# One load for two modulation weights, and four reorderings in an eight-core transformer, GRU and integrator kernel

### Which function is being tuned?

```python
# L0: block with modulation; dim 256, 16 heads of 128, T = 32
ada = (cond @ ada_w + ada_b)[:, None, :]
shift1, scale1, gate1, shift2, scale2, gate2 = split(ada, 6)
x1  = ln(x) * (1 + scale1) + shift1            # ln: (x - mean) / sqrt(var + 1e-6)
q, k, v = heads(x1 @ qkv_w + qkv_b)
o   = softmax(q k^T / sqrt(128)) v
x   = x0 + gate1 * (o @ out_w + out_b)
x   = x + gate2 * (gelu((ln(x) * (1 + scale2) + shift2) @ ffn_w1 + b1) @ ffn_w2 + b2)
y   = x0 + x
# L1: GRU over 32 steps, h(0) = cond
r = sigmoid(y_r + h W_hr); z = sigmoid(y_z + h W_hz)      # y_* = y @ W_ih + b
n = tanh(y_n + r * (h W_hn + b)); h = (1 - z) * n + z * h
x = y + h_all
# L2: attention over 8 blocks of time and a layer norm; L3: 32 Runge-Kutta steps with tanh(q) @ coupling
```

### What was edited?

Six things are changed. (1) The weights of scale 1 and shift 1 come in one load of 512 KB and not in two of 256 KB. (2) TensorE makes the two scale tiles ahead of the two variance sums, and `x - mean` is multiplied by the scale before it is multiplied by the inverse root, on VectorE (feature half 0) and on GpSimd (half 1). (3) In unit 1 ScalarE evicts `out_high(0, 0)` before it converts the first piece of unit 2's second weight half, and `query(1, 3)` before the second piece. (4) In the last unit VectorE's four transposes of unit 2's softmax are spread among the keys, and all four transposes of the last softmax go ahead of `out_low(2, 2)`. (5) Of step 0 of the GRU, all products that need only the first half of the given state and the bias are issued before TensorE waits for y. (6) The counts of idle matmuls: two before head sum 2 of unit 2 and not four, ten before y and not sixteen, two more behind the variance, and one fewer between the scale tiles.

```diff
@@ -84,7 +84,7 @@
-IDLE, GATED_MORE = (27, 3, 2, 6, 5, 22, 16), 3
+IDLE, GATED_MORE = (27, 3, 4, 6, 5, 22, 10), 3
@@ -108,7 +108,7 @@
-TAIL = (4, 6)
+TAIL = (2, 6)
...
@@ -407,9 +407,7 @@
             sp.dma_start(x_all[:, :, :], xT).then_inc(ld_x, 16)
-            for which in (SCALE1, SHIFT1):
-                own = slice(2 * P * which, 2 * P * which + 2 * P)
-                sp.dma_start(ada_sb[:, :, own], ada_w[:, :, own]).then_inc(ld_ada if which == SCALE1 else ld_shift, 16)
+            sp.dma_start(ada_sb[:, :, 0:4 * P], ada_w[:, :, 0:4 * P]).then_inc(ld_ada, 16)
             for third in range(3):
@@ -461,7 +459,7 @@
                 for j in (2 * which + n for n in tiles):
-                    if j % 2 and which in (SCALE1, SHIFT1):
+                    if j % 2 and which == SHIFT1:
                         keep_busy(1)
@@ -596,15 +594,14 @@
             keep_busy(IDLE[1])
+            pe.wait_ge(ld_small, 32)
+            pe.wait_ge(ld_ada, 16)
             for i in range(2):
+                ada_tiles(SCALE1, range(i, i + 1))
                 pe.wait_ge(sqd, KC * (i + 1))
             keep_busy(IDLE[2])
-            pe.wait_ge(ld_small, 32)
-            pe.wait_ge(ld_ada, 16)
-            ada_tiles(SCALE1)
             keep_busy(1)
-            pe.wait_ge(ld_shift, 16)
             ada_tiles(SHIFT1)
@@ -734,33 +731,6 @@
                                   start=c + part == 0, stop=False, skip_group_check=True)
-            keep_busy(IDLE[6])
-            pe.wait_ge(ihsp, 2)
-            pe.wait_ge(yhi, 1)
...
-            inputs("r")
             def state_sums(t):
@@ -796,6 +766,42 @@
                 return r
+            pe.wait_ge(bhn_s, 2)
+            pe.wait_ge(hh_dn, 3)
+            pe.wait_ge(gru_dve, GRU_FIRST)
+            products(0, "r", 1, 0)
+            products(0, "r", 0, 0)
+            ahead_n(0)
+            state_products(0, 1)
+            products(0, "z", 1, 0)
+            products(0, "z", 0, 0)
+            keep_busy(IDLE[6])
+            pe.wait_ge(ihsp, 2)
+            pe.wait_ge(yhi, 1)
...
+            inputs("r")
@@ -844,21 +850,20 @@
-                pe.wait_ge(gru_dve, gru_at(t - 1, "h1") if t else GRU_FIRST)
-                products(t, "r", 1, 0)
-                products(t, "r", 0, 0)
                 if t:
+                    pe.wait_ge(gru_dve, gru_at(t - 1, "h1"))
+                    products(t, "r", 1, 0)
+                    products(t, "r", 0, 0)
                     state_products(t, 1)
                     pe.wait_ge(in_first, 1)
-                    ahead_n(0)
-                    state_products(0, 1)
                 state_products(t, 0).then_inc(gru_pe, 1)
-                products(t, "z", 1, 0)
-                products(t, "z", 0, 0)
+                if t:
+                    products(t, "z", 1, 0)
+                    products(t, "z", 0, 0)
                 products(t, "z", 0, 1).then_inc(gru_pe, 1)
@@ -1058,10 +1063,10 @@
                             continue
+                        out_high(0, 0)
                         weights_high1(2, 0)
-                        out_high(0, 0)
+                        query(1, 3)
                         weights_high1(2, 1)
-                        query(1, 3)
                         out_high(0, 1)
@@ -1346,14 +1351,17 @@
             center(1)
-            for i in range(2):
-                dve.wait_ge(rsd, i + 1)
-                modulate(0, i, None, M)
             dve.wait_ge(ld_small, 32)
             for i in range(2):
+                dve.wait_ge(cen, KC * i + 1)
+                dve.wait_ge(sqd, KC * i + 1)
                 modulate(0, i, SCALE1, M)
+            for i in range(2):
+                dve.wait_ge(rsd, i + 1)
+                dve.wait_ge(modn, i + 1)
+                modulate(0, i, None, M)
             ada_add(SHIFT1)
@@ -1399,18 +1407,19 @@
                 elif u == 3:
-                    soft_turn(u - 1, range(BT))
+                    soft_turn(u - 1, range(2))
                 key(u, 2)
                 if u == NU - 1:
+                    soft_turn(u - 1, range(2, 3))
                     key(u, 3)
+                    soft_turn(u - 1, range(3, BT))
                     soft_a(u)
                     out_low(u - 1, 1)
-                    soft_turn(u, range(2))
+                    soft_turn(u, range(BT))
                     out_low(u - 1, 2)
-                    soft_turn(u, range(2, BT))
                     out_low(u - 1, 3)
@@ -1795,15 +1804,17 @@
                     pool.wait_ge(cen, 2 * KC)
-                    for i in range(2):
-                        pool.wait_ge(rsd, i + 1)
-                        TT(xc[:, 1, half(i)], xc[:, 1, half(i)], rs[:, half(i)], M).then_inc(mod_pool, 1)
                     for n, (which, op) in enumerate(((SCALE1, M), (SHIFT1, Ad))):
                         for i in range(2):
-                            pool.wait_ge(mod_pool, 2 * n + i + 1)
+                            pool.wait_ge(*((mod_pool, 3 + i) if n else (sqd, KC * (i + 1))))
                             own = by_batch(xc[:, 1, half(i)])
                             TT(own, own, ada_half(which, 1, i), op).then_inc(mod_pool, 1)
+                        if n == 0:
+                            for i in range(2):
+                                pool.wait_ge(rsd, i + 1)
+                                pool.wait_ge(mod_pool, i + 1)
+                                TT(xc[:, 1, half(i)], xc[:, 1, half(i)], rs[:, half(i)], M).then_inc(mod_pool, 1)
                     constants()
                     for kc, third, hi_, n, done in ((0, 2, whi0, 3, first_v), (1, 2, first_hi, 3, wsp1)):
```

More of the change, by code:

```diff
@@ L281, in build @@
             "first_hi", "first_v", "mod_pool", "gi_late", "brz_s"))
-        l_pe, l_dve, l_act, l_prep, rk_pe, rk_act, rk_dve, rk_pool, drv, last_row, mean_pe, centred, keys_pe, keys_act, rest_rows, beta_s, first_rows, gi_left, in_first, bh_s, wp_s, early_hi, early_lo, early_q, ld_shift, second_k, sq_s, brp_s = (sem(n) for n in (
+        l_pe, l_dve, l_act, l_prep, rk_pe, rk_act, rk_dve, rk_pool, drv, last_row, mean_pe, centred, keys_pe, keys_act, rest_rows, beta_s, first_rows, gi_left, in_first, bh_s, wp_s, early_hi, early_lo, early_q, second_k, sq_s, brp_s = (sem(n) for n in (
             "l_pe", "l_dve", "l_act", "l_prep", "rk_pe", "rk_act", "rk_dve", "rk_pool", "drv", "last_row", "mean_pe", "centred", "keys_pe",
-            "keys_act", "rest_rows", "beta_s", "first_rows", "gi_left", "in_first", "bh_s", "wp_s", "early_hi", "early_lo", "early_q", "ld_shift", "second_k", "sq_s", "brp_s"))
+            "keys_act", "rest_rows", "beta_s", "first_rows", "gi_left", "in_first", "bh_s", "wp_s", "early_hi", "early_lo", "early_q", "second_k", "sq_s", "brp_s"))
         def col(name, i):
@@ L798, in state_products, with input_product, inputs @@
                 return r
+            pe.wait_ge(bhn_s, 2)
[10 more added lines that the diff above has]
+            pe.wait_ge(yhi, 1)
+            def input_product(gate, c, which, i):
+                ms, own = slice((KC * GATES.index(gate) + c) * P, (KC * GATES.index(gate) + c) * P + P), tokens[which]
+                k, kind = i // 3, i % 3
+                r = pe.matmul(gates(gate, c, which), (ih_lo if kind == 1 else ih_hi)[:, k, ms], (y_lo if kind == 2 else y_hi)[:, k, own],
+                              start=c == 0 and i == 0 and (which == "late" or gate == "n"), stop=i == 5, skip_group_check=True)
+                if i == 5:
+                    r.then_inc(gi_mm, 1)
+            def inputs(gate):
+                for c in range(KC):
+                    for i in range(6):
+                        input_product(gate, c, "early", i)
+            for c in range(KC):
+                for i in (0, 1, 3, 4):
+                    input_product("n", c, "early", i)
+            pe.wait_ge(ylo, 1)
+            for c in range(KC):
+                for i in (2, 5):
+                    input_product("n", c, "early", i)
+            inputs("r")
             def block_product(to, weights, i, lo, hi_):
```

### What does the profiler show before the change?

One profiled execution on the slowest core, in us unless ns is written; L12 is line 12 of the kernel. 1 busy time (PEld: TensorE's weight loads), 2 busy tenths in 40 slices (PEclk: granted clock), 3 DMA queues, 4 the chain that ended last, 5 costly groups with the idle time before them and its releaser, 6 DMA issues.

```text
span 278.0 us, 13447 instructions; the slowest of 8 cores (276.5 to 278.0 us)
## 1 busy us (share of the span) xinstructions
PE 266.2 (96%) x5338; PEld 223.9 (81%) x5338; DVE 227.3 (82%) x1361; ACT 119.3 (43%) x564; POOL 144.9 (52%) x403
## 2 busy tenths in 40 slices
PE   8999999999999999999997999999999999999996
PEld 7767697879888889899996877777777777778775
DVE  4868796885876765555548999999999999999996
ACT  3677573442675553343354332333233333322231
POOL 3647959998161766756340454434443445434342
PEclk9999999999999999999999799999999999999999
DMA  5998999700000000000000000000000000000000
GB/s 156 302 286 252 258 237 374 233 37 2 2 1 2 4 5 2 4 6 2 6 4 2 2 4 2 6 12 6 2 6 2 13 2 6 2 14 2 4 5 13
DMA packets 5711, 15.86 MB, mean 57 GB/s; under 512 B 1040, under 2 KB 2192, under 8 KB 5520
## 3 DMA queue, kind: packets, MB, share of 16 engines
q1 hardware_dynamic: 5360, 14.94, 17.9%
q10 hardware_dynamic: 288, 0.06, 0.1%
HBM read 14.74 MB, written 0.26 MB: 54 GB/s over the span
## 4 chain that ended last, share of the span: by engine, by line
PE 44%; DVE 44%; issue 4%; DMA 3%; ACT 3%; POOL 1%; DVEq 0%; ACTq 0%
PE ps L452 13%; PE ps L787 8%; DVE ps L1666 7%; PE ps L581 6%; DVE ps L1671 5%; DVE cubed L1680 4%; DVE th_h L1660 4%; PE ps L944 4%; DVE cubic L1676 3%; DMA raw<-qkv_w 3%; PE ps L557 3%; PE ps L796 2%; DVE Pp L1736 2%; DVE s_p L1722 2%; DVE s_p L1710 2%
## 5 line engine op out<-in xcount | busy, mean ns | idle before, releaser
L581 PE MATMUL ps<-idle 128*128 128x128 bf16 x1016 | 87.1, 220 | 0.4 <-DVE s_bp L1616 0.2
L944 PEld LDWEIGHTS ps<-th_h,J_h 128*128 128x128 f16 x2048 | 62.3, 96 | 26.2 <-ACT th_h L1232 25.3
L944 PE MATMUL ps<-th_h,J_h 128*128 128x48 f16 (+1 forms) x2048 | 73.7, 176 | 4.6 <-DVE cubic L1688 0.5
L581 PEld LDWEIGHTS ps<-idle 128*128 128x128 bf16 x1016 | 59.5, 97 | 1.2 <-DVE s_bp L1616 0.4
L1232 ACT ACTIVATE th_h<-ps 128x16 f16<-128x16 f32 x127 | 23.4, 184 | 81.3 <-DVE ps L1666 81.3
L1680 DVE TENSOR_TENSOR_SCAN cubed<-cubic 128x64 f32<-128x64 f32 x128 | 36.8, 287 | 0.0
L1935 POOL TENSOR_TENSOR V__149<-Pp,Kt 128x64 f32<-128x64 f32 x32 | 10.2, 319 | 49.0 <-DVE Pp L1736 49.0
L787 PE MATMUL ps<-hp,hh_b 128*128 128x32 f16 (+2 forms) x768 | 31.8, 176 | 1.1 <-DVE hp L1566 0.4
L787 PEld LDWEIGHTS ps<-hp,hh_b 128*128 128x128 f16 x768 | 25.6, 96 | 4.5 <-DVE hp L1566 3.1
L1666 DVE SCALAR_TENSOR_TENSOR ps<-ps,cubed 128x16 f32<-128x16 f32 x127 | 23.5, 185 | 1.3 <-DVE s_p L1722 0.2
L1671 DVE SCALAR_TENSOR_TENSOR ps<-ps,cubed 128x16 f32<-128x16 f32 x127 | 23.5, 185 | 0.3 <-PE ps L944 0.2
(11 more groups left out here) (272 smaller groups left out, 645.7 us busy)
## 6 DMA issues: line engine op xcount, KB each, us to landing
raw<-qkv_w SPq DMA_DIRECT2D x6, 768.0 KB, 9.1
raw_wo<-out_w SPq DMA_DIRECT2D x4, 512.0 KB, 11.7
raw<-qkv_w SPq DMA_DIRECT2D x3, 512.0 KB, 7.9
f_raw<-ffn_w SPq DMA_DIRECT2D x2, 512.0 KB, 13.1
f_raw<-ffn_w SPq DMA_DIRECT2D x1, 1024.0 KB, 14.9
ada_sb<-ada_w SPq DMA_DIRECT2D x3, 256.0 KB, 4.8
ada_sb<-ada_w SPq DMA_DIRECT2D x1, 768.0 KB, 15.2
hh<-w_hh SPq DMA_DIRECT2D x1, 768.0 KB, 15.2
```

What stands on the lines that cost most here:

```text
L581: pe.matmul(ps[:, bank, 512 - P:512], idle[:, :], idle[:, :], start=False, stop=False, skip_group_check=True)
L944: return pe.matmul(copies(bank, c * B, many), J_h[:, w_, kk, c * P:c * P + P], repeated(th_h[:, k % 2, part, kk * B:kk * B + B], many), st ...
```

### How long did it take before?

| | |
|---|---|
| time, median of three (lowest to highest) | 279.89 us (279.82 to 281.29) |
| the profiled execution's own time | 279.87 us |
| its span on the slowest core (all cores) | 278.0 us (276.5 to 278.0) |
| granted TensorE clock, mean of each core | 0.994 to 1.000 |
| busy: TensorE matmul / VectorE / GpSimd / ScalarE | 266.2 (96%) / 227.3 (82%) / 144.9 (52%) / 119.3 us (43%) |
| chain that ended last | TensorE 44%, VectorE 44%, issue 4%, DMA 3%, ScalarE 3%, GpSimd 1% |
| moved by DMA | 15.86 MB, nearly all in the first 56 us |

### What happened to the run time?

The edit cost 1.1% of the run time.

The changed kernel took 283.71 us (282.12 to 283.97, six runs) against 280.01 us for the kernel before: a ratio of 1.0108, with a 95% interval of 1.0077 to 1.0139. It is slower by about 3 us by the ratio, which leaves out the runs in which a whole die shows a lower clock and a longer time (one of these six).

The account below looks back on a forecast made before the run. TensorE was taken to bound the kernel up to about 68 us, with the GRU behind it a chain through four engines. 0.1 + 0.5 + 0.0 + 0.1 = 0.7 us off 279.89 gave 279.2, said as 279.1 us; range 278.2 to 280.0.

Parts of the forecast that it names:

- The merged load lands by about 5.8 us, where TensorE first wants it: Modulation weights in the head: one issue less brings the load to about 5.8 us; the two loads landed at 4.7 and 6.7.
- A late load costs the head 0.8 us: Strongest way to a slower kernel: load lands at 6.7 us, variances start 0.9 us late, time becomes 280.2 us.
- slower by over 0.5%: Whole kernel: outcome given a chance of 0.04, against 0.77 for within 0.5% and 0.19 for faster by over 0.5%.
- The reordered first layer norm gains 0.1 us: First layer norm: TensorE does the same sums and tiles, only with two short waits filled; 0.1 us less.
- Unit 1 gains 0.5 us, by moving an eviction ahead of a weight conversion so that TensorE does not wait for o_lo: Unit 1: TensorE's only long wait, 0.5 us for o_lo, is taken away whole, as ScalarE is idle before it.
- The last unit, where VectorE's transposes were moved, gains nothing: Last unit: earlier keys save up to 0.2 us before the scores, but out_low of head 2 is delayed; counted 0.0 us.
- The products of the GRU's step 0 ahead of y gain 0.1 us of 0.3: Cell's entry: first scan comes some 0.3 us earlier, but y_lo before step 1's scan catches most; 0.1 us stays.
- The sum of the later parts: Unit 1, last unit and GRU entry together: 0.6 us off, 279.3 us.

### Why was the prediction wrong?

**The main cause.** The change moved the point at which TensorE first wants the modulation weights from 7.1 to 7.8 us (over the eight cores) to 5.3 to 6.2 us, and merged the scale's load with the shift's, so that it landed at 6.3 to 7.8 us and not at 4.7 to 5.9. On the cores where it came last TensorE idled 2.1 to 2.7 us, its granted clock fell to half, and the head, the part up to the end of the first layer norm, ended 2.5 to 5 us late. The time is that of the slowest of eight cores, and in each of the six runs at least one core had a mean clock of 0.980 to 0.988, where the lowest of the kernel before was 0.994 in its profiled run: 283.7 against 280.0 us. With the two loads put back alone the ratio to the kernel before was 0.9981; with the merged load alone in the kernel before it was 0.9987; with the wait filled by 2 us of matmuls on zeros it was 1.0010; the whole change has 1.0108.

**The merged load lands by about 5.8 us, where TensorE first wants it.** This step failed: it landed at 6.3 to 7.8 us. I took the landings of the slowest core of one run, 3.5 and 4.8 us after issue, as those of the kernel, and expected that one issue less would help. On the other cores of the same run of the kernel before, the scale's half took up to 4.7 us and the shift's half up to 6.9 us, so the second half landed at 6.7 to 8.8 us. The merged load came near the second half and not near the first.

**A late load costs the head 0.8 us.** This step failed too. I named the late load as the strongest way to a slower kernel and gave it 280.2 us: 0.9 us of wait, passed on nearly one to one. The wait was the right mechanism, but it was mis-sized (2.1 to 2.7 us on the four cores whose load came last), and the clock was put at nothing, without a reason. The head of core 7 ended 4.7 us later than before, at 16.2 and not 11.5 us. The trace divides it. In the changed kernel, core 3 (clock full) and core 7 (clock halved) run the same instructions; first the scale's first tile, then the first product of x_hi:

```profile
6.46 0.62 PE L468 MATMUL ps<-cnd,ada_sb 128*128 128x48 f32 x4 [0.58 <-DMA ada_sb<-ada_w]
...
11.84 0.39 PE L500 MATMUL ps<-x_hi,W_hi 128*128 128x256 f16 x2 [0.19 <-ACT x_hi L993]
```

```profile
7.58 0.90 PE L468 MATMUL ps<-cnd,ada_sb 128*128 128x48 f32 x4 [2.14 <-DMA ada_sb<-ada_w]
...
16.24 0.64 PE L500 MATMUL ps<-x_hi,W_hi 128*128 128x256 f16 x2
```

Core 7 began 1.1 us later and ended 4.4 us later: 5.4 us of work became 8.7 us. Against core 3, which waited 0.6 us itself, the late data cost 1.1 us and the clock 3.3 us. With the wait filled by matmuls on zeros no core's clock fell; a prediction for a change that opens a gap in TensorE must price the clock too. And I gave "slower by over 0.5%" a chance of 0.04 on one core's landings.

**The reordered first layer norm gains 0.1 us.** No gain is seen. With two loads in both, the first product of x_hi began at 11.4 us in the mean of the eight cores with the new norm (the changed kernel with the two loads put back) and at 11.4 us with the old one (the kernel before with only the later parts of the change: unit 1, the last unit and the GRU's step 0).

**Unit 1 gains 0.5 us, by moving an eviction ahead of a weight conversion so that TensorE does not wait for o_lo.** Half right. From the scores of unit 0 to those of unit 1, core 7 took 11.18 us before and 10.62 after, so the eviction moved ahead does remove the wait. But on the seven other cores this stretch took 10.6 us already before. The wait stood in the trace because the trace is of the slowest core, and it may have been the slowest for that very wait; the gain for the slowest of eight is less than the row says.

**The last unit, where VectorE's transposes were moved, gains nothing.** Mis-sized. On core 7 it gained 0.23 us before the last scores (10.55 us became 10.32 from the scores before them), as the row of the wait said, and 0.36 us between them and y. I feared that the next head sum would wait for `out_low`, and overlooked that the two attentions behind it had waited for the transposes. The chain of waits before, on core 7 (`BD` is what the transposes write, L557 and L555 are the attentions):

```profile
61.62 0.43 DVE BD L1327
62.05 0.03 issue
62.08 0.45 DVE BD L1327
62.53 0.04 issue
62.58 1.16 PE ps L557 x8
```

and after, where TensorE follows its own work without a break:

```profile
65.62 0.11 PE ps L574 x2
65.73 0.75 PE ps L450 x6
66.48 0.89 PE ps L555 x8
```

The 0.36 us are not sure. From the last scores to y it was 32.4 us on every core before and 32.0 in the changed kernel, but with the later parts alone four cores of eight took 32.4 to 32.5 us. On just these VectorE's product of the last softmax took 1.3 to 1.4 us, and on the other four 0.6 to 0.7.

**The products of the GRU's step 0 ahead of y gain 0.1 us of 0.3.** Right. From the first input product to the first scan it was 2.11 us and is 1.81 on every core; the next scan waits for `y_lo` of the late rows and gives 0.21 back, so 0.09 us stay.

**The sum of the later parts** was forecast as 0.6 us and measured as 0.8 us with these parts alone, as 0.28% (0.07 to 0.5%). The head, forecast at a gain of 0.1 us, decided the outcome with the other sign.

### What carries over to other kernels?

When a consumer is moved ahead, take the landing of its load from every core, and the latest one counts; a load that was in time for its consumer where it stood may be late for the same consumer in front. A gap in TensorE that is longer than those it has today costs more than its own length, because the clock may fall and stay down for microseconds of full work: here the head ended 4.4 us later on a core that waited 2.1 us than on one that waited 0.6, and filling the gap with useless matmuls was cheaper than leaving it open. If two loads have consumers at different times, keep them apart and the early one first.

### What did the runs show of the hardware that was not expected?

**Which core falls changes from run to run.** In the profiled run of the changed kernel cores 5 and 7 had a mean clock of 0.980; in other runs of the same kernel cores 0, 1, 4 or 5 were at 0.980 or 0.981. The same wait of 2.1 us put cores 0 and 2 at half clock for some 3.5 us and core 7 for some 10 us (mean clocks of 0.89 and 0.68 over 16 us).

**A step of the GRU 0.3 us long, at a fixed place in the program.** Step 27 takes 2.04 us and not 1.72 on all eight cores, in all three kernels with the new layer norm (the changed one, the one with two loads, the one with the wait filled), and in none of the three with the old one. VectorE at this step in the changed kernel, core 3:

```profile
136.06 0.26 DVE L1575 TENSOR_TENSOR_SCAN hp<-gains,terms__118 128x48 f16<-128x48 f32 x1
136.54 0.23 DVE L1578 TENSOR_TENSOR_SCAN terms__118<-za,terms__118 128x32 f32<-128x32 f32 x1 [0.22 <-DVE hp L1575]
```

A pause of 0.22 us lies between two scans whose operands are ready; it is at the same instruction on core 0, which reaches it 2.5 us later. The new norm gives VectorE more waits, which shifts every later instruction of its program, so I suspect the supply of instructions; no run tested that. The 0.3 us take back what the products ahead of y had won at the entry.

**VectorE and GpSimd hold each other up.** With the two loads put back, core 3 was the slowest of its run. From the scores of unit 2 to those of unit 3 it took 11.3 us, as did core 6 of the changed kernel, and all other cores of both took 10.3 us. The same product of the softmax with the two loads put back, on core 3 and then on core 1:

```profile
51.45 1.49 DVE L1325 TENSOR_TENSOR Pr<-Pr,sm 128x256 f32<-128x256 f32 x1
```

```profile
50.60 0.43 DVE L1325 TENSOR_TENSOR Pr<-Pr,sm 128x256 f32<-128x256 f32 x1
```

On core 3 it started while this instruction of GpSimd ran, and ended 0.27 us behind it; on core 6 of the changed kernel the same pair gave the same 1.49 and 0.27 us:

```profile
50.77 1.90 POOL L1771 TENSOR_SCALAR f_hi<-f_raw 128x2048 f16<-128x2048 f32 x1 [0.73 <-DVE W_lo L1280]
```

The Trainium skill's "GPSIMD Engine Reference" says in its opening table that GpSimd shares its SBUF interfaces with VectorE, with contention for instructions of two SBUF inputs; the product has two, and this trace agrees: 0.43 us became 1.49. On core 3 of the changed kernel the product started 0.14 us ahead of GpSimd's instruction; it then took 0.44 us, and the other 2.06 us and not 1.90. Which core meets the long case is a matter of alignment. The two slow cores took 0.9 us more than the others in this stretch, more than the 0.8 us that the later parts of the change gained, and 15.3 us where the others took 13.9 to 14.5 in the stretch before it.
